# Low parts of V made by one engine, weight subtractions between sends, epsilon moved to the root

**Profile.** How to read it: one execution, slowest core, us unless ns; L and a number is a source line. 1 busy time by engine, 2 the same in 40 slices (tenths; PEclk the granted TensorE clock), 3 DMA queues, 4 the chain that set the end, 5 groups by cost and what they waited for, 6 DMA issues and landing times.

```text
span 717.6 us, 17380 instructions
## 1 busy us (share of the span) xinstructions
PE 619.5 (86%) x5932; PEld 531.2 (74%) x5932; DVE 582.1 (81%) x1415; ACT 464.8 (65%) x736; POOL 340.8 (47%) x451
## 2 busy tenths in 40 slices
PE   3527799999999999785889999989999989999980
PEld 3525688888888888683678888877888877788870
DVE  4859988998999888688998788786989997847494
ACT  2838897787887874357675755737687646665540
POOL 2314553553554511122352327475766726777772
PEclk9857999999999999997999999999999999999995
DMA  9984669779889730000031023012000115442345
GB/s 163 84 82 36 54 67 104 69 76 95 78 83 92 71 39 0 0 1 17 1 53 28 12 64 100 16 34 71 31 28 19 53 39 135 137 125 69 124 155 164
DMA packets 48946, 47.87 MB, mean 67 GB/s; under 512 B 7493, under 2 KB 42133, under 8 KB 48885
## 3 DMA queue, kind: packets, MB, share of 16 engines
q0 software_dynamic: 22464, 25.08, 30.8%
q1 hardware_dynamic: 25270, 20.44, 11.4%
q10 hardware_dynamic: 1152, 1.57, 0.8%
HBM read 84.74 MB, written 12.66 MB: 136 GB/s over the span
## 4 chain that ended last, share of the span: by engine, by line
PE 35%; DVE 8%; issue 4%; ACT 4%; POOL 1%; DMA 1%; POOLq 0%; DVEq 0%; ACTq 0%
PE PS L1286 21%; PE PS L1737 5%; PE PS L1711 5%; DVE work L245 2%; DVE work L1174 1%; ACT work L253 1%; DVE work L1140 1%; ACT work L1331 1%; DVE work L1193 1%; PE PS L1705 1%; POOL ys L1653 1%; PE PS L1680 1%; PE PS L1731 1%; PE PS L1313 1%; DVE X L1893 1%
## 5 line engine op out<-in xcount | busy, mean ns | idle before, releaser
L1286 PE MATMUL PS<-V,work 128*128 128x258 f16 x4048 | 458.7, 275 | 40.9 <-ACT V L1428 30.6
L1286 PEld LDWEIGHTS PS<-V,work 128*128 128x128 fp8e4 x4048 | 393.5, 98 | 103.7 <-issue 48.6
L253 ACT ACTIVATE work<-s_row,s_big 128x512 uint8<-128x512 f32 (+1 forms) x254 | 201.8, 864 | 60.7 <-DVE work L1174 55.4
L245 DVE TENSOR_SCALAR work<-s_row,neg_s 128x512 uint8<-128x512 f32 (+1 forms) x258 | 163.8, 637 | 1.5 <-ACT s_row L900 1.5
L1174 DVE TENSOR_TENSOR work<-mask,work 128x512 uint32<-128x512 uint32 x128 | 91.6, 716 | 50.1 <-PE PS L1286 32.7
L210 POOL DMA_DIRECT2D raw<-in_adj x128 | 70.6, 556 | 78.9 <-DVE turned L219 58.2
L1193 DVE TENSOR_TENSOR work<-mask,work 128x512 uint32<-128x512 uint32 x126 | 92.6, 735 | 0.1
L1484 POOL TENSOR_TENSOR work<-work 128x258 f32<-128x258 f32 x56 | 44.6, 806 | 69.2 <-ACT work L1331 69.2
L228 ACT ACTIVATE mask<-turned 128x2048 uint16 (+2 forms) x36 | 61.7, 1714 | 18.3 <-DVE turned L219 18.3
L1331 ACT ACTIVATE work<-PS,AC 128x258 f32<-128x258 f32 x128 | 51.9, 474 | 32.2 <-PE PS L1286 28.3
L574 POOL DMA_INDIRECT xs<-mask x56 | 58.0, 1036 | 27.9 <-issue 15.2
(11 more groups left out here) (216 smaller groups left out, 615.9 us busy)
## 6 DMA issues: line engine op xcount, KB each, us to landing
raw<-in_adj POOLq DMA_DIRECT2D x128, 128.0 KB, 6.6
mask<-xs SPq DMA_DIRECT2D x70, 64.5 KB, 2.0
s_row<-s_rows SPq DMA_DIRECT2D x14, 256.0 KB, 3.9
V<-ys SPq DMA_DIRECT2D x7, 512.0 KB, 4.5
X<-in_x SPq DMA_DIRECT2D x8, 256.0 KB, 4.9
mask<-in_L_ffn_W SPq DMA_DIRECT2D x2, 1024.0 KB
out_x<-X ACTq DMA_DIRECT2D x24, 64.0 KB
xs<-raw SPq DMA_DIRECT2D x2, 516.0 KB
```

The costliest lines, as they stand in the source:

```text
L245: last = nc.vector.tensor_scalar(gate8[j % 2][:, :, s], s1_row[:, w % 2, :], neg_s2[:, SUB * j + s:SUB * j + s + 1], float(ONE_BYTE), ALU. ...
L253: last = nc.scalar.activation(gate8[j % 2][:, :, s], s1_row[:, w % 2, :], ACT.Relu, scale=BIG, bias=s2_big[:, SUB * j + s:SUB * j + s + 1])
L1286: last = nc.tensor.matmul(acc(ib, m), lhs[:, s, ib * P:ib * P + P], V[m][:, SUB * j + s, :], start=(j == 0 and s == 0), stop=(j == PANELS ...
```

**Starting point.**

- median of 3 runs: 719.33 us (719.08 to 720.3)
- the profiled execution: 719.95 us, span 717.6 us
- TensorE matmul busy: 619.5 us (86%)
- VectorE busy: 582.1 us (81%)
- ScalarE busy: 464.8 us (65%)
- GpSimd busy: 340.8 us (47%)
- TensorE waits for ScalarE's low half of V[1] (L1428): 30.6 us, 13 times
- layer 1, panel 3, between the matmuls of L1313 that open it and those that open panel 4: 30.19 us
- the same from panel 5 to 6, and from 6 to 7: 31.02 and 31.01 us
- layer 0, first panel: even chunks also have a transpose of 1.24 us on VectorE: 

**Reference program.**

```python
def gnn(node, adj, W, a):                 # layer 1 the same, with alpha 0.2; it returns att @ (h @ W) alone
    h = node @ W
    e = leaky_relu((h @ a[:F])[:, None] + (h @ a[F:])[None, :], 0.01)
    att = softmax(where(adj > 0, e, -9e15), axis=1)
    return h + att @ node

x = x + gnn(layernorm(x), adj, W0, a0)
x = x + layernorm(x) @ Wf.T + bf
x = x + gnn1(layernorm(x), adj, W1, a1)
x = x + moe(layernorm(x))                 # top 2 of 8 experts, each relu(x W1 + b1) W2 + b2
```

**Patch.** Both factors of V carry 2048, so that VectorE makes both low halves with one instruction each, and the hops over GpSimd (L1495) and ScalarE (L1428) are gone. At the end of a panel VectorE adds the low sums in one instruction, in place of two of GpSimd (L1488, L1490). Epsilon, which VectorE added to the variance (L429), comes in as the bias of ScalarE's root, and GpSimd makes the sum again for its own factors. In panel 4, GpSimd's four subtractions of weights stand between pairs of sends, not behind all eight.

```diff
         def norm_root(act, v):
             act.wait_ge(stats_ready, v + 1)
-            nc.scalar.activation(std4, var4, ACT.Sqrt).then_inc(root_done, 1)
+            if v == 0:
+                act.wait_ge(const_ready, 1)
+            nc.scalar.activation(std4, mean_var[:, :, 1], ACT.Sqrt, bias=eps1).then_inc(root_done, 1)
...
             for s in range(SUB):
                 last = nc.vector.bn_aggr(mean_var[:, s, :], moments[:, s, :])
-            route_link(last)
-            nc.vector.tensor_scalar(var4, mean_var[:, :, 1], EPS, None, ALU.add).then_inc(stats_ready, 1)
+            last.then_inc(stats_ready, 1)
...
         def norm_factors(pool, v):
+            pool.wait_ge(stats_ready, v + 1)
+            nc.gpsimd.tensor_scalar(var4, mean_var[:, :, 1], 1.0, EPS, ALU.mult, ALU.add)
             pool.wait_ge(inv_ready, v + 1)
...
         def last_factors(dve):
             dve.wait_ge(root_done, PANELS)
+            nc.vector.scalar_tensor_tensor(var4, mean_var[:, :, 1], EPS, mean_var[:, :, 1], ALU.add, ALU.max)
...
-                nc.vector.tensor_scalar(BD[:, 0, :], BD[:, 0, :], V_SCALE * LOW, None, ALU.mult)
-                nc.vector.tensor_scalar(BD[:, 1, :], BD[:, 1, :], V_SCALE, None, ALU.mult)
+                nc.vector.tensor_scalar(BD[:], BD[:], V_SCALE * LOW, None, ALU.mult)
...
             def finish(dve, w):
-                dve.wait_ge(summed_ready, w + 1)
+                wait_alone(dve, scaled_used, 4 * w + 6)
                 dve.wait_ge(summed_used, w + 1)
+                nc.vector.scalar_tensor_tensor(summed[:, :, 0:F + 1], summed[:, :, F + 1:VCOLS], 1.0 / LOW,
+                                               summed[:, :, 0:F + 1], ALU.mult, ALU.add).then_inc(lows_added, 1)
+                dve.wait_ge(lows_added, w + 1)
...
             def low_part(dve, c):
-                dve.wait_ge(v_high, 2 * c + 1)
-                nc.vector.scalar_tensor_tensor(V[0][:, SUB * c:SUB * c + SUB, F + 1:VCOLS],
-                                               V[0][:, SUB * c:SUB * c + SUB, 0:F + 1], -LOW, product[c % 2][0],
-                                               ALU.mult, ALU.add).then_inc(v_low[0], 1)
+                for m in range(2):
+                    dve.wait_ge(v_high, 2 * c + 1 + m)
+                    nc.vector.scalar_tensor_tensor(V[m][:, SUB * c:SUB * c + SUB, F + 1:VCOLS],
+                                                   V[m][:, SUB * c:SUB * c + SUB, 0:F + 1], -LOW, product[c % 2][m],
+                                                   ALU.mult, ALU.add).then_inc(v_low, 1)
...
                     if 0 < c < PANELS - 1:
                         high_parts(act, c + 1)
-                    act.wait_ge(v_rest, c + 1)
-                    nc.scalar.mul(V[1][:, SUB * c:SUB * c + SUB, F + 1:VCOLS], product[c % 2][1], LOW)\
-                        .then_inc(v_low[1], 1)
...
-                    wait_alone(pool, scaled_used, 4 * w + 6)
-                    lows = summed[:, :, F + 1:VCOLS]
-                    nc.gpsimd.tensor_scalar(lows, lows, 1.0 / LOW, 0.0, ALU.mult, ALU.add).then_inc(lows_scaled, 1)
-                    pool.wait_ge(lows_scaled, w + 1)
-                    nc.gpsimd.tensor_tensor(summed[:, :, 0:F + 1], summed[:, :, 0:F + 1], lows, ALU.add)\
-                        .then_inc(summed_ready, 1)
                 for c in range(PANELS):
-                    pool.wait_ge(v_high, 2 * c + 2)
-                    nc.gpsimd.tensor_tensor(product[c % 2][1], product[c % 2][1],
-                                            V[1][:, SUB * c:SUB * c + SUB, 0:F + 1], ALU.subtract).then_inc(v_rest, 1)
...
-                        if w >= 3:
+                        if w >= 3 and w != 4:
                             send(pool, w - 3)
...
                         if w == 4:
                             pool.wait_ge(W1_loaded, 16 * 2)
                             for q in range(SUB):
+                                send(pool, w - 3, range(2 * q, 2 * q + 2))
                                 cols = slice(n * q, n * q + n)
                                 nc.gpsimd.tensor_tensor(flat(W1_in)[:, cols], flat(W1_in)[:, cols],
                                                         flat(W1_last)[:, cols], ALU.subtract).then_inc(W1_less, 1)
```

More of the change, by code:

```diff
@@ L332, in gnn_moe_kernel @@
         zeros = take_raw([ROW], F16, 2)
+        eps1 = take_raw([1])
         take_turned = carve(turned[:].bitcast(U8).rearrange("p a b -> p (a b)"))
@@ L567, in place, with send @@
                     .then_inc(placed, 1)
-        def send(pool, v):
+        def send(pool, v, rows=range(2 * SUB)):
             pool.wait_ge(placed, v + 1)
             pool.wait_ge(part_low, v + 1)
-            for n in range(2 * SUB):
+            for n in rows:
                 nc.gpsimd.indirect_dma_start(
@@ L997, in _ @@
                 if layer == 1:
-                    nc.vector.scalar_tensor_tensor(VF[:, 0, :], BD[:, 0, :], V_SCALE * LOW, rstd[:],
-                                                   ALU.mult, ALU.mult)
-                    nc.vector.scalar_tensor_tensor(VF[:, 1, :], BD[:, 1, :], V_SCALE, rstd[:], ALU.mult, ALU.mult)\
+                    nc.vector.scalar_tensor_tensor(VF, BD[:], V_SCALE * LOW, rstd[:].rearrange("p (o t) -> p o t", o=1)
+                                                   .to_broadcast((P, 2, TILES)), ALU.mult, ALU.mult)\
                         .then_inc(factors_ready, 1)
                     dve.wait_ge(factors_ready, 1)
-                nc.vector.tensor_scalar(BD[:, 0, :], BD[:, 0, :], V_SCALE * LOW, None, ALU.mult)
-                nc.vector.tensor_scalar(BD[:, 1, :], BD[:, 1, :], V_SCALE, None, ALU.mult)
+                nc.vector.tensor_scalar(BD[:], BD[:], V_SCALE * LOW, None, ALU.mult)
         def attention_stage(layer):
@@ L1012, in attention_stage @@
             v_high = stage_sem(L + "v_high")
-            v_rest = stage_sem(L + "v_rest")
-            v_low = [stage_sem(f"{L}v_low{m}") for m in range(2)]
+            v_low = stage_sem(L + "v_low")
             gates, gates_last = all_gates[layer], all_gates_last[layer]
@@ L1021, in attention_stage @@
             scaled_used = stage_sem(L + "scaled_used")
-            lows_scaled = stage_sem(L + "lows_scaled")
-            summed_ready = stage_sem(L + "summed_ready")
+            lows_added = stage_sem(L + "lows_added")
             rden_ready = stage_sem(L + "rden_ready")
@@ L1135, in products @@
                     if c >= 2:
-                        dve.wait_ge(v_low[m], c - 1)
+                        dve.wait_ge(v_low, 2 * c - 3 + m)
                     factor = (BD, VF1)[layer][:, m, SUB * c:SUB * c + SUB].rearrange("p (s o) -> p s o", o=1)\
@@ L1265, in pe_panel @@
                     for j in range(PANELS):
-                        for low in v_low:
-                            pe.wait_ge(low, j + 1)
+                        pe.wait_ge(v_low, 2 * j + 2)
                         routed = layer == 1 and w >= 2 and j == 0
@@ L1364, in high_parts @@
                     act.wait_ge(product_ready, 2 * c + 1 + m)
-                    nc.scalar.mul(V[m][:, SUB * c:SUB * c + SUB, 0:F + 1], product[c % 2][m], (1.0 / LOW, 1.0)[m])\
+                    nc.scalar.mul(V[m][:, SUB * c:SUB * c + SUB, 0:F + 1], product[c % 2][m], 1.0 / LOW)\
                         .then_inc(v_high, 1)
@@ L1390, in constants @@
                 nc.gpsimd.memset(zeros, 0.0)
+                nc.gpsimd.memset(eps1, EPS)
                 nc.gpsimd.memset(gate_row, 0.0)
@@ L1437, in _ @@
                         settle(act, 1, c // 2, range(half * (c % 2), half * (c % 2) + half))
-                for low in v_low:
-                    act.wait_ge(low, PANELS)
+                act.wait_ge(v_low, 2 * PANELS)
                 end_panel(act, 0, True)
@@ L1501, in _ @@
                             load_adj(pool, 1 + n // 4, n % 4, range(2 * (k % 2), 2 * (k % 2) + 2))
-                for low in v_low:
-                    pool.wait_ge(low, PANELS)
+                pool.wait_ge(v_low, 2 * PANELS)
                 if layer == 0:
```

**Forecast.** TensorE was taken to set the pace nearly everywhere, VectorE in each layer's first panel and layer 1's panels 4 to 6. Terms -3 + 1 - 5.5 = -7.5 us gave 711.8 us, between 708.5 and 715.0.

**After the run.** Run time stayed within half a per cent, down by 0.48%.

The changed kernel takes 716.42 us (median, 715.5 to 718.83) against 719.33 us before: 2.9 us less, a ratio of 0.9952 with a 95% interval of 0.9935 to 0.9969. Faster, by 2.9 of the 7.5 us forecast. The span of the profiled execution went from 717.6 to 714.9 us.

What follows compares the result with a forecast made beforehand.

Steps and rivals of the forecast that it cites:

- most of 6.4 us would come back: Layer 1, panels 4 to 6: moving the epsilon addition off VectorE wins back 5.5 of 6.4 us lost.
- some loss for it: Layer 1, panels 4 to 6: gates stretched between the sends, with VectorE's new instruction (about 0.7 us), use a little slack.
- all of the 4.8 us lost in panel 4: Layer 1, panel 4: 35.0 us against panel 3's 30.19, lost while VectorE's epsilon addition lasts 4.81 us.
- a little slack: Layer 1, panels 4 to 6: used up by VectorE's new end-of-panel instruction (about 0.7 us) and gates stretched between sends.
- forecast to gain: Layer 1, panels 5 and 6: each 0.8 us over panel 3 for panel 4's reason; counted in the 6.4 us.
- Forecast -3 us: First panel of layer 1: shorter VectorE turns, and no TensorE wait for the hop at the end, together save 3 us.
- 0.2 us less: First panel of layer 1, each chunk: gate stretch of 0.88 us goes, a second low half of 0.67 us comes.
- The eight turns of VectorE: First panel of layer 1: each turn about 0.2 us shorter, 1.6 us over eight chunks.
- the end of the hop over GpSimd and ScalarE: End of layer 1's first panel: TensorE no longer waits for this hop; counted within the 3 us saved.
- Forecast +1 us: Layer 0: four chunks gain 0.2 us, four lose 0.67: 2 us on, of which 1 taken as the hop goes.
- VectorE has room for its new sum there: Outside the panels where VectorE falls behind: VectorE has room for its new instruction at each panel's end; no loss counted.
- -5.5: Layer 1, panels 4 to 6: 5.5 us of the 6.4 us lost comes back when the epsilon addition leaves VectorE.

Runs made afterwards that it cites:

- the low parts alone: Kernel before with only both low halves of V made by VectorE; sums, epsilon and order of sends as before: 718.3 us, ratio 0.9973 (0.9958 to 0.9989).

**Why the prediction was right in direction and wrong in size.**

**The main cause.** The change was forecast to save 7.5 us and saved 2.9, because the stall of panels 4 to 6 in layer 1 did not go. That stall is made by GpSimd's twelve weight subtractions (128x512, about 1.2 us each): whichever mask, gate or addition comes next on VectorE is held while they run, and TensorE waits for VectorE. With the subtractions cut to two columns, and all of VectorE's new work left in, the kernel took 708.41 us in place of 716.42, and each of the three panels 30.2 us. So the subtractions cost the changed kernel 8 us. In the kernel before, the three panels took 6.5 us more than three times panel 3; the subtractions were not cut there.

**The step that failed.** The prediction read one row: an addition on 128x4 values that lasted 4.81 us beside subtractions of 4.94 us. It concluded that this instruction waits, so that most of 6.4 us would come back when it left VectorE, and took 5.5 us. The row did not say that: the instruction that was held was the one that stood there. With the addition alone taken from VectorE, the mask behind it took 5.22 us where it takes 0.69 elsewhere, and the kernel took 720.51 us against 719.97: nothing won. In the whole change, the three panels became 2.2 us longer (35.25, 31.99 and 31.99 us, from 35.0, 31.02 and 31.02). Rows for reading it right were in view. The prediction itself counted a gate held from 0.50 to 1.38 us beside another GpSimd subtraction. And in panel 5 of the kernel before, the later subtractions of weights hold a gate (usually 0.51 us) and a mask (usually 0.68):

```profile
516.64 1.17 POOL L1528 TENSOR_TENSOR mask<-mask 128x512 f16<-128x512 f32 x1 [1.52 <-ACT mask L1380]
516.66 1.46 DVE L245 TENSOR_SCALAR work<-s_row,neg_s 128x512 uint8<-128x512 f32 x1
...
520.83 1.16 POOL L1528 TENSOR_TENSOR mask<-mask 128x512 f16<-128x512 f32 x1
520.88 1.66 DVE L1174 TENSOR_TENSOR work<-mask,work 128x512 uint32<-128x512 uint32 x1
```

The Trainium skill has a general case in "SBUF — State Buffer", section "Who interferes with whom": a VectorE instruction with two inputs in SBUF contends with a GpSimd instruction that reads SBUF. By the same section, a VectorE instruction in a mode that uses both of the engine's port pairs contends with GpSimd, and of the two the one that issues first keeps the shared pair for its whole length while the other "fully blocks". The trace agrees for masks and additions with two inputs: 5.22 us in place of 0.69, and 2.91 in place of 1.14 for four additions to X. Gates (1.76 us in place of 0.51) and the addition on 128x4, with one input each, are held too; whether they run in that mode no run here shows. Searches of 128x8 beside a subtraction keep their 0.16 us.

**Spreading the subtractions between the sends.** The prediction left some loss for it, but it removed nothing. Four subtractions held four instructions, for 1.72 + 1.25 + 1.77 + 1.04 = 5.8 us above their usual durations, where the one addition had lost 4.6 (4.81 less the 0.17 us that it takes in panel 3). Spreading can help: the two holds in the rows above, of about 1 us each and 4 us apart, cost TensorE less than 0.2 us. In panel 4 there are four, of up to 1.8 us, in the stretch in which VectorE also finishes the panel before, and TensorE waited 0.65 and 2.16 us.

**TensorE's clock in panel 4.** The prediction put all of the 4.8 us lost in panel 4 down to VectorE. In the kernel before, TensorE waits 3.17 us there, and behind the wait its granted clock is 0.50 (1.2 GHz) for 3.4 us. Estimated from that, half of the 3.4 us, 1.7 us, is lost to the clock; with the wait this makes 4.9 us, against the 4.8 us lost. In the changed kernel the same happens behind waits of 0.65 and 2.16 us: 16 matmuls in 3.30 us, where at the full clock of 2.4 GHz 31 are done. With the low sums put back on GpSimd the waits were 0.22 and 2.23 us, the clock stayed at 1.00, and panel 4 took 32.96 us. So of the 2.3 us between the two kernels in panel 4 about 1.7 are the clock's. The rest is VectorE's: holds of 0.18 + 1.90 + 1.04 + 1.70 = 4.8 us in place of 5.8, and a shorter end of the panel. In panels 5 and 6, where the clock does not fall, VectorE's new sum costs 0.3 us each: a little slack, as forecast. Each of these is one traced execution; the clock of the others in this stretch is not shown.

**Panels 5 and 6.** They were forecast to gain and each lost 0.97 us. Before, the held addition also delayed ScalarE's root, behind which ScalarE makes the third high part of the weights; GpSimd waited for that, and its four subtractions came as two, one and one. With epsilon moved, the root comes early, three run in a row (3.38 us in place of 2.28), and TensorE waits 1.64 us in place of 0.51, though VectorE is held for less in all (3.1 us in panel 5, from 3.9). With epsilon alone moved these panels take the same 31.9 us.

**First panel of layer 1.** Forecast -3 us; measured -1.76 us from the first chunk to the opening of panel 2. The mechanism was right: with GpSimd's subtraction gone the gates take 0.55 us, and a chunk in the middle of the panel takes 4.42 us in place of 4.70, where 0.2 us less was forecast. The eight turns of VectorE, forecast at 1.6 us, gave all of the 1.76, though not evenly (the first chunk 1.2 us shorter, the second 0.6 longer). The mis-sized term was the rest, 1.4 us for the end of the hop over GpSimd and ScalarE. It gave nothing: TensorE did not wait at the last chunk before either, and from its start to the opening of panel 2 both kernels take 36.35 us.

**Layer 0.** Forecast +1 us; measured -0.74 us from the first chunk to the transposes behind the layer. Its first panel is indeed slower, by 1.5 us: 35.6 us from the first chunk to the last, against 34.1. But the panels after it are 2.2 us shorter (201.4 against 203.7 us). This goes with GpSimd's two sums: the four kernels that have them there take 203.7 to 204.8 us, the two that have not 201.4, and the sums put back made layer 0 2.7 us longer. The prediction had said that VectorE has room for its new sum there, and had not asked what the end of GpSimd's sums gives back. The trace shows two things. The second sum holds a gate (1.35 us in place of 0.52). And GpSimd issues the loads of the adjacency behind its sums, so that VectorE's transposes waited for them 4.9 us in all; in the changed kernel they never do, and with the sums put back they wait 6.5 us. How much each gives was not tried.

**The sum, by the two traces:** start of layer 0 -1.2, the rest of layer 0 -0.7, the stage between the layers -0.5, first panel of layer 1 -1.8, panels 4 to 6 +2.2, the stretch from panel 7 on -0.7: -2.7 us of span. The -0.5 goes with the low parts: that stage takes 37.9 us in both kernels that make them over GpSimd and 37.4 to 37.6 in the four that do not. The start and the end, -1.9 us together, no run ties to a part of the change: the start is at 56.9 us before, at 56.4 with epsilon or the low parts alone, and at 55.6 in the changed kernel; and the stretch from panel 7 on takes 154.1 us before, 153.4 after, and 154.1 again with the subtractions cut, which lie ahead of it. The three terms of the prediction, -3, +1 and -5.5, came out as -1.8, -0.7 and +2.2, together -0.3 us. That the time fell as far as it did is so in part luck.

**What to carry to other kernels.**

Where GpSimd runs tensor instructions beside a VectorE with little slack, count their duration on VectorE too; taking away the one instruction that the trace shows as held only names the next. Before taking a long instruction for the cause, look for others that are long beside the same neighbour. Moving such work off GpSimd pays when VectorE can do it in less time than it is held (the first panel of layer 1); look also at what GpSimd does behind it, as the loads of layer 0 show. Moving it in time pays only where VectorE has a lead or does what is not held. A wait of TensorE can cost more than its length: read the granted clock behind it. And when a wait goes, look at what it paced: here a shorter chain to ScalarE's root let three subtractions run in a row and lengthened the stall.

**What the runs showed of the hardware.**

Cut to two columns, GpSimd's subtractions still have spans of up to 1.05 us in the trace, but hold nothing: the mask here starts inside such a span and takes its 0.68 us.

```profile
474.82 1.05 POOL L1526 TENSOR_TENSOR mask<-mask 128x2 f32<-128x2 f32 x1
475.14 0.68 DVE L1197 TENSOR_TENSOR work<-mask,work 128x512 uint32<-128x512 uint32 x1
```

So a long span of a GpSimd instruction does not by itself mean that VectorE is held. The twelve spans go from 0.20 to 1.05 us; why they differ, and whether VectorE holds GpSimd in the long ones, was not tried.

With 512 columns the hold reaches beyond the recorded span. In panel 4 of the changed kernel the first addition to X began at 472.39 us and takes 0.35 us elsewhere. It lasted until 474.45 us, though the subtraction beside it is recorded from 473.01 to 474.28 us: at its usual length the addition would have ended before that start. The mask of 2.40 us in the same panel began 0.56 us before its subtraction, recorded from 464.88 us, and ended 0.55 us behind it, nearly a whole usual duration (0.68 us). So the hold seems to begin some tenths of a microsecond before the recorded start. GpSimd's spans are rough, and the traces do not show that a VectorE instruction already under way is held, nor which of the two was issued first.

Also, the granted clock of TensorE fell to 0.50 for 3.4 us behind a wait of 3.17 us (kernel before) and behind waits of 0.65 and 2.16 us, 5.8 us apart (changed kernel); it stayed at 1.00 behind waits of 0.22 and 2.23 us and behind single waits of 1.64 us.
